# The first projection and the first attention of a two-layer decoder in one block, with twelve of the sixteen projection tiles computed inside the attention's units

**Trace summary.** How to read it: one execution, slowest core, us unless ns; L and a number is a source line. 1 busy time by engine, 2 the same in 40 slices (tenths; PEclk the granted TensorE clock), 3 DMA queues, 4 the chain that set the end, 5 groups by cost and what they waited for, 6 DMA issues and landing times. The chain is left out here.

```text
span 1064.3 us, 21403 instructions
## 1 busy us (share of the span) xinstructions
PE 940.1 (88%) x6146; PEld 489.8 (46%) x6146; DVE 776.3 (73%) x1667; ACT 632.4 (59%) x1564; POOL 467.6 (44%) x719
## 2 busy tenths in 40 slices
PE   3569999999999998789979999999999997878197
PEld 2112233323332334456645555565555554458197
DVE  7788999999999986576665666665666565676564
ACT  3628888888888885222236656556565663345154
POOL 4221454445445553401024545444454454576544
PEclk9758999999999997689989999999999999697598
DMA  4000000000000000076342000000000000000240
GB/s 87 3 12 25 1 2 2 1 0 0 0 0 0 0 0 2 15 293 275 155 130 79 9 6 9 14 5 7 9 10 8 5 2 1 0 1 7 85 127 21
DMA packets 34776, 37.37 MB, mean 35 GB/s; under 512 B 15962, under 2 KB 31622, under 8 KB 33553
## 3 DMA queue, kind: packets, MB, share of 16 engines
q1 hardware_dynamic: 31664, 15.00, 5.5%
q0 software_dynamic: 3040, 21.55, 5.2%
HBM read 15.54 MB, written 21.45 MB: 35 GB/s over the span
## 5 line engine op out<-in xcount | busy, mean ns | idle before, releaser
L676 DVE TENSOR_REDUCE a_nmax<-a_rows 128x2 f32<-128x1024 f32 x256 | 299.2, 1218 | 14.6 <-PE a_rows L518 11.4
L815 ACT ACTIVATE a_probs<-a_turned 128x512 f32<-128x512 f32 x512 | 269.7, 603 | 43.8 <-PE a_turned L540 42.1
L1304 POOL TENSOR_TENSOR a_prob<-a_prob,a_rinv 128x256 f32<-128x256 f32 (+3 forms) x128 | 159.4, 1253 | 165.4 <-DVE a_rinv L1503 164.9
L1496 DVE TENSOR_REDUCE a_nmax<-a_score 128x2 f32<-128x256 f32 (+3 forms) x128 | 105.5, 825 | 114.3 <-PE a_score L1349 110.3
L1446 ACT ACTIVATE a_prob<-a_score,a_nmax 128x128 f32<-128x128 f32 (+3 forms) x256 | 132.7, 523 | 82.5 <-DVE a_nmax L1496 78.3
L540 PE MATMUL a_turned<-a_q,a_qk 32*128 32x512 bf16 x512 | 137.2, 391 | 6.1 <-ACT a_probs L815 4.4
L503 PE MATMUL a_acc<-a_probs,a_vg 128*32 128x512 f32 x1024 | 139.0, 615 | 0.8 <-ACT a_probs L815 0.7
L518 PE MATMUL a_rows<-a_qk 32*128 32x512 bf16 x512 | 111.9, 401 | 13.2 <-DVE a_nmax L676 6.2
L540 PEld LDWEIGHTS a_turned<-a_q,a_qk 32*128 32x128 bf16 x512 | 35.2, 91 | 152.9 <-ACT a_probs L815 129.2
L1346 PE MATMUL a_score<-a_k_s,a_q_s 64*128 64x384 f32 (+3 forms) x512 | 103.7, 481 | 1.9 <-ACT a_prob L1446 1.3
L1509 DVE COPY a_pt<-a_turn 128x128 f32<-128x128 f32 (+3 forms) x224 | 92.4, 447 | 3.5 <-PE a_turn L1360 3.4
(11 more groups left out here) (333 smaller groups left out, 1576.8 us busy)
## 6 DMA issues: line engine op xcount, KB each, us to landing
xs_sorted<-m_blank POOLq DMA_DIRECT2D x9, 1935.0 KB, 6.8
m_m_w<-L_ffn_w SPq DMA_DIRECT2D x8, 512.0 KB, 7.8
c_xs<-xs_sorted SPq DMA_DIRECT2D x23, 129.0 KB, 2.1
a_wq<-L_attn_Wq SPq DMA_DIRECT2D x32, 64.0 KB, 2.1
g_X<-x SPq DMA_DIRECT2D x4, 256.0 KB, 3.8
g_m_wgu<-L_ffn_gate_up_proj SPq DMA_DIRECT2D x8, 128.0 KB, 2.7
g_m_wdn<-L_ffn_down_proj SPq DMA_DIRECT2D x8, 64.0 KB, 2.5
m_m_b<-L_ffn_b POOLq DMA_DIRECT2D x1, 512.0 KB, 4.8
```

The costliest lines, as they stand in the source:

```text
L676: dve.tensor_reduce(nmax[i % 2][:, p // 2, (p % 2) * 2:(p % 2) * 2 + 2], rows[n % 2][:, :, :], AX_X, ALU.max, negate=True).then_inc(row_ou ...
L815: act.activation(probs[:, (tb % 2) * 4 + j, :], turned[n % 3][:, :], ACT.Exp, scale=float(HD0) ** -0.5).then_inc(turn_out, 1)
L1304: pool.tensor_tensor(pr, pr, spread(rinv[:, t % RING, :], 2, width), ALU.mult).then_inc(scl, 1)
L1496: dve.tensor_reduce(nmax[:, t % RING, :], score[t % 2][:, :, 0:width], AX_X, ALU.max, negate=True).then_inc(mx, 1)
```

**Starting point.**

| | us |
|---|---|
| median of three runs | 1068.12 (1065.25 to 1070.79) |
| the profiled execution, its own time | 1065.98 |
| the profiled execution, span | 1064.3 |

**Task.**

```python
x = layernorm(x)                        # over 128
qkv = x @ w_qkv                         # (4, 512, 384): 16 tiles of 128 tokens
q, k, v = split(qkv)                    # each to 16 heads of width 8
q1, q2 = split(q, 2, -1)                # two halves of width 4
k1, k2 = split(k, 2, -1)
a1 = softmax(q1 @ k1.T * 8 ** -0.5)     # 512 x 512 for each batch and head
a2 = softmax(q2 @ k2.T * 8 ** -0.5)
lam = exp(dot(lambda_q1, lambda_k1)) - exp(dot(lambda_q2, lambda_k2)) + 0.8
out = (a1 - lam * a2) @ v
out = out / sqrt(mean(out ** 2) + 1e-6) * norm_w * 0.2
y = reshape(out) @ wo
```

**Modification.** The two blocks become one, `stage_front`. Before the units start, only the four tiles of the first batch are projected, with the same work on ScalarE, VectorE and GpSimd as before. The layer norm of the other three batches is applied by GpSimd between its placements instead of by VectorE, and their transposes run on TensorE just before the units and in bodies -1 and 0. The other twelve tiles are projected one at a time in slot 12 of bodies 1 to 17: one matmul into a `turned` bank and one ScalarE copy into `later`. GpSimd alone then splits and places such a tile in the body after, with 12 instructions for each tile. The lambda vectors are loaded near the start. Units -1 to 18 are written out, the loop of six runs twice, and the rearranging copies `lay_out` for the first two batches go away, since their units are written in place.

```diff
-def stage_project0(nc, g, dram, out):
+def stage_front(nc, g, dram):
...
+        lp = LayerNorm(sc, g, [quarter[0], turned[2], acc[:, :], turned[2]], tag="lp")
+        first_bank = [turned[0], turned[1]]
...
-        LOOPED = (4, N - 4)
+        FIRST = 19
+        LOOPED = (FIRST - 3, N - 4)
+        LATER = {1: 4, 2: 5, 3: 6, 4: 7, 6: 8, 8: 9, 10: 10, 12: 11, 14: 12, 15: 13, 16: 14, 17: 15}
...
-            first, rounds = 7, (N - 1 - 7) // SIX
+            first, rounds = FIRST, (N - 1 - FIRST) // SIX
...
+                items += [("later", 0)] if k == 12 and i in LATER else []
...
+                if (i + 1) in (QUADS, 2 * QUADS):
+                    pe.wait_ge(spread_out, SB * ((i + 1) // QUADS))
+                if i == FIRST:
+                    pe.wait_ge(spread_out, NT - SB)
...
+            def later_tile(i, r):
+
+                n, t = turn_item(i, ("later", 0)), LATER[i]
+                wait(pe, turn_out, n - 2 + TURNS0 * r)
+                lp.ready(pe, t // SB)
+                pe.matmul(turned[n % 3][:, 0:3 * D], g.XT[:, t * P:(t + 1) * P], wqkv[:, :], start=True, stop=True
+                          ).then_inc(turn_in, 1)
...
+                    if (i, k) == (-1, 12):
+                        pe.wait_ge(s_smallc, 2)
+                        lp.tensor(pe, (2,))
+                    if (i, k) == (0, 7):
+                        lp.ready(pe, 1)
+                        lp.tensor(pe, (3,))
...
+                    if k == 11 and i in LATER:
+                        later_tile(i, r)
...
+                    elif what == "later":
+                        t = LATER[i] - SB
+                        wait(act, spread_out, t - 1)
+                        act.activation(later[t % 2][:, :], turned[n % 3][:, 0:3 * D], ACT.Copy).then_inc(turn_out, 1)
...
+            for n in range(SB):
+
+                pool.wait_ge(s_hi, n + 1)
+                for dst, src in placements(n, "q", "hi", hi):
+                    last = pool.tensor_copy(dst, src)
+                last.then_inc(placed["pool"], 1)
+                if n < B - 1:
+                    lp.vector_norm(pool, (n + 1,))
...
+            def split_later(i, r):
+
+                n = LATER[i]
+                t = n - SB
+                k = n % 2
+                pool.wait_ge(turn_out, turn_item(i, ("later", 0)) + 1 + TURNS0 * r)
+                pool.tensor_copy(hi[:, k, :], later[t % 2][:, 0:2 * D]).then_inc(split, 1)
+                pool.tensor_copy(g.v_tok[:, QUADS * (n // SB):QUADS * (n // SB) + QUADS, n % SB, :],
+                                 later[t % 2][:, 2 * D:3 * D].rearrange("p (g w) -> p g w", g=QUADS)).then_inc(split, 1)
+                pool.wait_ge(split, 5 * t + 1)
+                pool.tensor_tensor(rest[:, k, :], later[t % 2][:, 0:2 * D], hi[:, k, :], ALU.subtract).then_inc(split, 1)
+                pool.wait_ge(split, 5 * t + 3)
+                pool.tensor_copy(mid[:, k, :], rest[:, k, :]).then_inc(split, 1)
+                pool.wait_ge(split, 5 * t + 4)
+                pool.tensor_tensor(lo[:, k, :], rest[:, k, :], mid[:, k, :], ALU.subtract).then_inc(split, 1)
+                for which in ("q", "k"):
+                    for dst, src in placements(n, which, "hi", hi) + placements(n, which, "mid", mid):
+                        pool.tensor_copy(dst, src)
+                pool.wait_ge(split, 5 * t + 5)
+                for which in ("q", "k"):
+                    for dst, src in placements(n, which, "lo", lo):
+                        last = pool.tensor_copy(dst, src)
+                last.then_inc(spread_out, 1)
...
                     if i == N - 1:
-                        for b in range(3):
-                            lay_out(b)
+                        lay_out(2)
...
+                if i - 1 in LATER:
+                    split_later(i - 1, r)
```

More of the change, by code:

```diff
@@ L207 @@
 K_SLOTS = {"hi": [(0, 2, 3), (5, 1, 1)], "mid": [(1, 2, 3)], "lo": [(2, 1, 1)]}
-def stage_project0(nc, g, dram, out):
+def stage_front(nc, g, dram):
     with ExitStack() as ctx:
-        sc = Scope(nc, ctx, "p0")
-        bank = [sc.ps(f"bank{i}", [P, 512]) for i in range(2)]
-        ln = LayerNorm(sc, g, [sc.ps(f"ln{i}", [P, 512]) for i in range(2)])
+        sc = Scope(nc, ctx, "a0")
         wqkv = sc.sb("wqkv", [P, 3 * D])
@@ L219, in stage_project0 @@
         lo = sc.sb("lo", [P, 2, 2 * D], BF16)
[L220 to L223, removed]
+        later = [sc.sb(f"later{i}", [P, 3 * D]) for i in range(2)]
         ctx_rows = sc.sb("ctx_rows", [KEYS, B, D])
         gw = sc.sb("gw", [E, D])
-        small_in, s_small, s_smallc = sc.sem("small_in"), sc.sem("small_turned"), sc.sem("small_copied")
@@ L227, in stage_project0 @@
-        placed = {n: sc.sem("placed_" + n) for n in ("pool", "act", "act_hi", "dve")}
[L228 to L354, removed]
-                act.wait_ge(s_hi, n + 1)
-                for dst, src in single_placements(n, "k", "hi"):
-                    last = act.activation(dst, src, ACT.Copy)
-                last.then_inc(placed["act_hi"], 1)
-            place_mid(NT - 1)
-            act.wait_ge(s_small, 1)
-            act.activation(g.ctx_t[:, :], ln.psum[0][:, 0:P], ACT.Copy).then_inc(s_smallc, 1)
-            act.activation(g.gwt[:, :], ln.psum[0][:, P:P + E], ACT.Copy).then_inc(s_smallc, 1)
@@ L367, in stage_attention0 @@
-def stage_attention0(nc, g):
-    with ExitStack() as ctx:
-        sc = Scope(nc, ctx, "a0")
+        lamv = sc.sb("lamv", [P, 4, HD0])
+        lamp = sc.sb("lamp", [P, 2, HD0])
+        lams = sc.sb("lams", [P, 4])
+        neglam = sc.sb("neglam", [P, 1])
+        x_in = [sc.sem(f"x_in{b}") for b in range(B)]
+        placed = {n: sc.sem("placed_" + n) for n in ("pool", "act", "act_hi", "dve")}
+        (w_in, const, tok0, tok1, qkv, s_hi, s_v, s_rest, s_mid, s_lo, small_in, s_small, s_smallc, lam_in, lam, split,
+         spread_out) = (
+            sc.sem(n) for n in ("w_in", "const", "q_padded", "k_padded", "qkv", "hi_done", "v_done", "rest_done",
+                                "mid_done", "lo_done", "small_in", "small_turned", "small_copied", "lam_in", "lam",
+                                "later_split", "later_placed"))
@@ L415, in stage_attention0 @@
             "biased", "max", "shifted", "exp", "sum", "cross_recip", "w_turned", "w_copied", "cross_out", "cross_residual"))
-        lamv = sc.sb("lamv", [P, 4, HD0])
-        lamp = sc.sb("lamp", [P, 2, HD0])
-        lams = sc.sb("lams", [P, 4])
-        neglam = sc.sb("neglam", [P, 1])
-        (row_in, row_out, turn_in, turn_out, cut, nm, pv, os_, rl, vgs, comb, pc, vzero, lam_in, lam) = (
+        (row_in, row_out, turn_in, turn_out, cut, nm, pv, os_, rl, vgs, comb, pc, vzero) = (
             sc.sem(n) for n in (
                 "rows_filled", "rows_read", "turned_filled", "turned_read", "shift_cut", "shift_placed", "pv_done",
-                "acc_copied", "recip_done", "v_placed", "combined", "pool_chain", "v_zeroed", "lam_in", "lam"))
+                "acc_copied", "recip_done", "v_placed", "combined", "pool_chain", "v_zeroed"))
         block = sc.block()
@@ L427, in stage_attention0, with placements, single_placements @@
         CHAIN = 9
-        LOOPED = (4, N - 4)
+        FIRST = 19
+        LOOPED = (FIRST - 3, N - 4)
+        LATER = {1: 4, 2: 5, 3: 6, 4: 7, 6: 8, 8: 9, 10: 10, 12: 11, 14: 12, 15: 13, 16: 14, 17: 15}
+        def placements(n, which, part, buf):
+            tok, slots, col = {"q": (g.q_tok, Q_SLOTS, 0), "k": (g.k_tok, K_SLOTS, D)}[which]
+            units = slice(QUADS * (n // SB), QUADS * (n // SB) + QUADS)
+            dst = tok[:, units, n % SB, :].rearrange("p g (j s d) -> p g j s d", s=W0 // HALF, d=HALF)
+            src = buf[:, n % 2, col:col + D].rearrange("p (g j d) -> p g j d", g=QUADS, d=HALF)
+            return [(dst[:, :, :, s0:s0 + step * (count - 1) + 1:step, :], spread(src, 3, count))
+                    for s0, count, step in slots[part]]
+        def single_placements(n, which, part, buf):
+            return [(to[:, :, :, i, :], src[:, :, :, i, :])
+                    for to, src in placements(n, which, part, buf) for i in range(to.shape[3])]
         def run(eng, body):
-            first, rounds = 7, (N - 1 - 7) // SIX
+            first, rounds = FIRST, (N - 1 - FIRST) // SIX
             for i in range(-1, first):
@@ L476, in _, with load_x @@
         def _(sp):
+            def load_x(b):
+                sp.dma_start(g.X[:, SB * b:SB * b + SB, :],
+                             dram["x"][b].rearrange("(t p) d -> p t d", p=P)).then_inc(x_in[b], 16)
+            load_x(0)
+            sp.dma_start(wqkv[:, :], dram["L0_attn_w_qkv"]).then_inc(w_in, 16)
             for n, name in enumerate(("L0_attn_lambda_q1", "L0_attn_lambda_k1", "L0_attn_lambda_q2",
                                       "L0_attn_lambda_k2")):
-                sp.dma_start(lamv[:, n, :], g.dram[name].partition_broadcast(P)).then_inc(lam_in, 16)
```

(128 more changed lines are left out.)

**Predicted.** The prediction took TensorE and VectorE as both full in the units, and the whole projection as standing in the path before them. 1068.1 - 31.5 + 10.5 + 1 - 1 = 1047 us, with 1037 to 1056 holding it 8 times in 10.

**Outcome.** Change in run time: -1.1%.

| | before | after |
|---|---|---|
| median, us | 1068.26 (1065.25 to 1070.79) | 1056.37 (1050.33 to 1058.08) |
| the profiled execution, its own time | 1065.98 | 1055.15 |
| the profiled execution, span | 1064.3 | 1053.4 |

The ratio of after to before is 0.9893, with a 95% interval of 0.9863 to 0.9923, over four runs of each. The changed kernel is 11.9 us faster; the forecast was 21 us, and the measured median lies just above the top of the range.

A forecast was written before the change was run, and what follows sets the result against it.

The forecast's parts named there:

- the price of the layer norms given to GpSimd: Before the units: GpSimd normalises a batch in about 1.8 us, estimated from VectorE's 7.3 us for four batches.
- The start: Ahead of the units: first attention copy near 23 us instead of 54.58, giving back about 31.5 us.
- The price of a tile in the units: In the units: 0.7 to 0.9 us per later tile, nearer 1.7 at half clock, 10.5 us for twelve.
- The transposes in bodies -1 and 0: In bodies -1 and 0: the moved transposes add about 1 us.
- That ScalarE's copy hides: In the units: ScalarE's copy of a later tile hides beside TensorE's work, with no time added.
- The reason given for the price: In the units: TensorE, busy 10.41 of 10.6 us, has 0.2 us left for a tile's 0.88 us.
- GpSimd's split in the units: In the units: twelve instructions per tile take 5.5 to 6 us, nearly fit odd bodies, and cost little in even ones.
- The feared case: In the units: splits take 11 to 12 us, units with tiles end 5 to 6 late, about 1080 us; slower 0.04.
- The later stages: At the end: dropping two `lay_out` copies saves about 1 us.

**Why the forecast had the direction but not the size.**

The kernel became faster for the reason that was forecast: twelve of sixteen projection tiles, the meeting of the engines and the wait for the lambda loads left the path ahead of the units. It gained 11.9 us and not 21. The step that failed most is the price of the layer norms given to GpSimd, 1.8 us for each batch in the forecast and 3.1 to 3.5 measured, which took 4.2 us from the gain at the start; besides, a wait in front of the loop was left out of the sum, and a later stage gave some back, for which nothing was forecast. In what follows a body is the step of the attention that handles one of its 32 units, 10.25 to 10.7 us long at full clock before the change.

**The main cause of the measured 11.9 us** is an exchange: the first copy of the attention starts at 28.6 us instead of 54.6, a gain of 26.0 us, and the units are then longer by 12.8 us, of which 10.4 us are eleven tiles at 0.95 us in bodies 2 to 17; 2.4 us more go behind the units, which makes 10.8 us between the two profiled executions. With the matmul of a tile cut to 2 columns its body fell from 11.27 to 10.74 us, and with ScalarE's copy cut to 2 columns instead it stayed at 11.27 us. So TensorE's stretch is the cause: 0.84 us for the tile, about 0.3 us of that its two weight loads, and 0.17 us of waiting for a bank. It is paid in full although TensorE had 0.69 us to spare in that body (9.56 of 10.25 us), because the tile stands directly ahead of eight matmuls with v, and TensorE ran one behind the other: the tile from 110.04 us, these from 110.88, and the next scores only from 111.88. For some 1.9 us nothing fills the score banks, and VectorE idles 1.06 us where it ran without a pause before. Whether another slot would be cheaper was not tried.

**The start: 31.5 us forecast, 26.0 measured.** The step that failed is the price of the layer norm of a batch on GpSimd. The prediction took 1.8 us for it from what VectorE had spent on the same operation. GpSimd spends 3.1 to 3.5 us for a batch. With these norms put back on VectorE, the first copy moved from 28.6 to 24.4 us, which gives 4.2 of the 5.5 missing us. The views of the operation, first before and then after (ns, least, median, most):

```profile
L132 DVE TENSOR_SCALAR g_XN<-g_X,p_ln_mv,p_ln_rstd x16: 311/336/3694, 9.8 to 16.8; 128x128 f32<-128x128 f32 x16
```

```profile
L132 POOL TENSOR_SCALAR g_XN<-g_X,a_lp_mv,a_lp_rstd x12: 786/818/1037, 16.0 to 26.1; 128x128 f32<-128x128 f32 x12
```

One such operation takes 0.34 us on VectorE and 0.82 us on GpSimd, 2.4 times as long; the four of a batch, which overlap on VectorE, take 1.08 us there and 3.1 to 3.5 us on GpSimd. VectorE's sum of 7.3 us for sixteen looked slower only because two of them, which overlap, took 3.69 and 3.50 us. The Trainium skill gives in its page "GPSIMD Engine Reference", section "Performance versus the Vector engine", one measured ratio, 1.96 for a tensor_tensor add of 2048 fp32 elements; this case has another operation and 128 elements, and its ratio is higher, 2.4. The other 1.3 us of the missing start were not separated: VectorE waited 2.24 us for the second batch of x, which is now issued behind the weights and the lambdas, but it normalised the first at 10.13 us, only 0.3 us later than before.

**The price of a tile in the units: right in its kind, a little low, and helped by the clock.** The forecast was 0.7 to 0.9 us for each tile at full clock, from the 0.88 us of the matmul, nearer 1.7 us at half clock, and 10.5 us in all; measured were 0.93 to 1.02 us, 10.4 us for eleven tiles. The twelfth lies in body 1, at the half clock. Where half clock held to the end of that body it took 16.48 us with a tile (the last four tiles one body earlier) and 14.67 us without one (the kernel before), so it costs 1.8 us and the twelve cost 12.2. In the profiled execution of the changed kernel full clock came within body 1, which took 14.19 us, 0.5 us less than before; that the tiles seem to cost 9.9 us there, near the 10.5 us forecast, is luck. The transposes in bodies -1 and 0 added 0.3 us and not 1. That ScalarE's copy hides was right. The reason given for the price, that TensorE has only 0.2 us left in a unit, holds for every other body alone; in the rest it has 0.69 us left and pays as much.

**GpSimd's split in the units: right that it fits, wrong that it makes no wait.** The twelve instructions take 4.7 us from first to last, below the 5.5 to 6 that were forecast, and a body that has only a split takes 10.59 us as it did before. The feared case, with all units ending when GpSimd does, did not come. (Its time was added up wrongly too: 1068.1 - 31.5 + 60 us are some 1097 us and not 1080.) What was left out is the wait in front of the loop: the last tile is projected in body 17 and split in body 18, and TensorE waits for it in body 19. It stands idle for 1.3 us there. With the last four tiles one body earlier the wait was gone, and the same stretch of units was 2.44 us shorter. Of that 1.2 us are the wait itself (11.52 us for the body, against 10.33 before); the other 1.2 us (11.86 against 10.63 for the next body) were a half clock behind it, which came in one profile of the changed kernel and not in a second one.

**The later stages: forecast 1 us shorter, measured 2.4 us longer.** The rearranging copies that were dropped show no gain: from the last copy of the units to the first matmul of the next stage it is 65.4 us before and 65.7 after. The loss is in the second layer's cross attention, whose code is the same. It took 53.3 us at a granted clock of 0.85 before and 58.0 us at 0.77 after; the stages ahead of it were 2.8 us shorter together and hide more than half of that. The stages of the cross attention, first of the kernel before, then of the changed one:

```profile
909.00:963.00 54.00, 44.85 (x215) 30.41 (x215) 36.22 (x83) 25.22 (x50) 39.15 (x42) 0.85 0.00 1
```

```profile
893.00:951.00 58.00, 48.97 (x213) 33.90 (x214) 36.90 (x83) 24.78 (x50) 39.60 (x43) 0.77 0.00 1
```

VectorE, ScalarE and GpSimd are busy for as long as before, within 0.7 us; only TensorE's time grew, with its lower clock. Six profiles of kernels with the change, of which four differ from it in one edit each, took 54.8 to 58.0 us there, and two of the kernel before took 53.3 us each. From the last copy of the units to the end of the span it was 685.1 and 684.9 us before, and 686.1 to 693.5 us in the six. So the loss differs from execution to execution but was never absent. Why the clock is lower there after the change is not settled: nothing that was run separates it.

Together: 5.5 us less at the start, 1.3 us more in the units (12.8 us, against 10.5 and 1 forecast) and 2.4 us behind them, against a forecast of 1 us back at the end for the dropped copies, make 10.2 us, the difference between 21 us forecast and 10.8 us between the two profiled executions. A second profile of the same changed kernel came out 4.6 us shorter (1048.8 us of span against 1053.4), of which 1.9 us are body 1, 1.1 us the half clock behind the wait and 1.4 us the stages behind the units, so some us of this account belong to the single execution.

**What to carry to other kernels.**

Work that is moved off a bare stretch into a pipelined one costs there what it holds up on the engine that feeds the others, here 0.95 us for a matmul of 0.84 to 0.88 us, even where that engine has idle time elsewhere in the step; count that first, and count the serial stretch by the engine that will now run its steps, with that engine's own price for the operation. Look for the last item of the moved work: here the consumer waited for that one alone, and moving it a step earlier took the wait away without a new one. A row that names a releaser is a hint: the copy blamed for 8.8 us cost nothing, and a wait put down to VectorE was GpSimd's.

**What the runs showed of the hardware.**

- The same kernel begins its units at half clock (granted clock 0.50, the level of 1.2 GHz) and rises to full at different moments: with the rise at about 50.9 us body 1 took 12.29 us, with the rise at about 55.7 us 14.19 us, and in the four kernels that differ from it in one edit, where the half clock lasted to the end of the body or nearly so, 15.4 to 16.5 us. A gain of 2 or 3 us elsewhere can hide behind that. The Trainium skill says in "TensorE: Matmul & The Clock Gate", section "What's actually happening", that the monitor behind the clock runs free of the kernel, so that the moment of the rise depends on where in its cycle the matmuls begin; by that rule, two executions of the same kernel may differ, as 12.29 and 14.19 us do. The page gives half a microsecond to either side for the moment of the rise; here it moved by some 4.8 us, and the measurement decides.
- An idle TensorE of 1.3 us in the middle of full units was followed by half clock in one execution (granted clock 0.72 over the next 6 us, 11.86 us for the unit) and by full clock in another (1.00, 10.72 us). Three kernels that have the same wait and differ in one edit kept full clock there as well (10.61 to 10.63 us).
- In the kernel before, two of VectorE's sixteen norm operations took 3.69 and 3.50 us instead of 0.34, in the stretch in which GpSimd ran a memset of 3.59 us (from 12.38 us on). The mean of the group, 742 ns, hid this and misled the estimate. The trace shows them at the same time, not what they share. The two of VectorE:

```profile
L132 DVE TENSOR_SCALAR g_XN<-g_X,p_ln_mv,p_ln_rstd x2: 3503/3598/3694, 12.4 to 12.6; 128x128 f32<-128x128 f32 x2
```
